# Attention in a hybrid block: 32-row score products, one PSUM bank per head, and the causal mask of the weights left to GpSimd

**Trace summary.** How to read it: one execution, slowest core, us unless ns; L and a number is a source line. 1 busy time by engine, 2 the same in 40 slices (tenths; PEclk the granted TensorE clock), 3 DMA queues, 4 the chain that set the end, 5 groups by cost and what they waited for, 6 DMA issues and landing times.

```text
span 115.9 us, 2333 instructions; the slowest of 8 cores (113.6 to 115.9 us)
## 1 busy us (share of the span) xinstructions
PE 105.1 (91%) x817; PEld 88.3 (76%) x817; DVE 79.3 (68%) x225; ACT 79.9 (69%) x178; POOL 46.2 (40%) x70
## 2 busy tenths in 40 slices
PE   0279989999999999999999879999989999999991
PEld 0148868977799999999853546666649999999991
DVE  2537069978468646999765689871673895897781
ACT  2540677586879999999435895777177897777720
POOL 6269208999302888999200176444000000000000
DMA  2988006786173055000000000000000007500001
GB/s 49 142 229 313 8 0 191 229 270 221 31 209 127 9 158 204 0 3 6 0 0 0 0 3 0 6 0 0 6 0 0 0 3 156 214 0 0 0 0 45
DMA packets 2939, 8.20 MB, mean 71 GB/s; under 512 B 592, under 2 KB 1008, under 8 KB 2928
## 3 DMA queue, kind: packets, MB, share of 16 engines
q1 hardware_dynamic: 2624, 7.80, 22.3%
q10 hardware_dynamic: 304, 0.27, 1.3%
HBM read 7.91 MB, written 0.15 MB: 70 GB/s over the span
## 4 chain that ended last, share of the span: by engine, by line
PE 77%; DVE 8%; ACT 5%; DMA 5%; issue 2%; DVEq 1%; ACTq 1%; POOL 0%
PE PS L862 8%; PE PS L896 8%; PE PS L867 7%; PE PS L897 7%; PE PS L898 7%; PE PS L863 7%; DMA front_s<-front_w 5%; PE PS L712 3%; PE PS L965 3%; PE PS L1069 3%; PE PS L1050 2%; PE PS L1040 2%; PE PS L732 1%; PE PS L1015 1%; PE PS L694 1%
## 5 line engine op out<-in xcount | busy, mean ns | idle before, releaser
L1300 DVE TENSOR_TENSOR h_lo<-PS,h_hi 128x512 fp32r<-128x512 f32 x34 | 23.2, 686 | 9.9 <-ACT PS L563 9.5
L345 POOL TENSOR_TENSOR w_lo<-raw,w_hi 128x512 fp32r<-128x512 f32 x18 | 22.8, 1294 | 13.5 <-ACT w_hi L490 13.5
L562 ACT ACTIVATE h_hi<-PS 128x512 fp32r<-128x512 f32 (+1 forms) x38 | 22.4, 590 | 4.6 <-PE PS L867 4.6
L563 ACT ACTIVATE PS<-PS 128x512 f32<-128x512 f32 x34 | 20.9, 615 | 0.0
L862 PE MATMUL PS<-XH,w_hi 128*128 128x256 f32 x72 | 20.4, 285 | 0.5 <-DVE XH L1292 0.4
L896 PE MATMUL PS<-h_hi,w_hi 128*128 128x256 f32 x72 | 20.4, 283 | 0.0
L867 PE MATMUL PS<-XL,w_hi 128*128 128x256 f32 x72 | 20.3, 281 | 0.0
L897 PE MATMUL PS<-h_hi,w_lo 128*128 128x256 f32 x72 | 20.2, 280 | 0.0
L898 PE MATMUL PS<-h_lo,w_hi 128*128 128x256 f32 x72 | 20.1, 280 | 0.0
L863 PE MATMUL PS<-XH,w_lo 128*128 128x256 f32 x72 | 20.0, 279 | 0.0
L862 PEld LDWEIGHTS PS<-XH,w_hi 128*128 128x128 f32 x72 | 13.5, 188 | 0.8 <-DVE XH L1292 0.8
(11 more groups left out here) (230 smaller groups left out, 203.3 us busy)
## 6 DMA issues: line engine op xcount, KB each, us to landing
raw<-moe_w SPq DMA_DIRECT2D x9, 512.0 KB, 4.8
gates_b<-gates_d SPq DMA_DIRECT2D x2, 768.0 KB, 5.4
mamba_s<-mamba_w SPq DMA_DIRECT2D x1, 662.0 KB, 6.3
gates_b<-gates_d SPq DMA_DIRECT2D x2, 256.0 KB, 3.8
front_s<-front_w SPq DMA_DIRECT2D x1, 131.0 KB, 3.7
front_s<-front_w ACTq DMA_DIRECT2D x1, 131.0 KB, 5.3
X<-x SPq DMA_DIRECT2D x1, 64.0 KB, 2.2
X<-x ACTq DMA_DIRECT2D x1, 64.0 KB, 2.9
```

The costliest lines, as they stand in the source:

```text
L345: pool.tensor_tensor(w_lo[:, k, part, :], raw[:, k, part, :], w_hi[:, k, part, :].bitcast(F32), ALU.subtract).then_inc(s_w_lo, 1)
L562: act.activation(h_hi[:, n % RING, cols], PS[:, n % RING, cols], ACT.Silu)
L563: act.activation(whole(n, cols), PS[:, n % RING, cols], ACT.Silu).then_inc(m_hi[m], 1)
L1300: dve.tensor_tensor(h_lo[:, n % RING, cols], whole(n, cols), h_hi[:, n % RING, cols].bitcast(F32), ALU.subtract).then_inc(m_lo[m], 1)
```

**Timings so far.**

- time, median of 3 runs: 117.44 us (117.04 to 117.69)
- the profiled execution: 117.61 us, span of its slowest core 115.9 us (cores 113.6 to 115.9)
- granted TensorE clock: 1.00 on all cores
- busy over the span: PE 105.1, ACT 79.9, DVE 79.3, POOL 46.2 us
- busy from 68 to 82 us of the span (14.00 us): PE 13.84, ACT 10.23, DVE 9.10, POOL 6.94 us
- on the chain of waits, from 64.17 to 82.28 us: transposes of keys and queries, then products without a gap from 67.67 us to the last transposes of the result

**Reference program.**

```python
q = concat([rms_norm(q_c), rms_norm(q_c) @ W_QR.T])        # per head, width 16
k = concat([rms_norm(k_c), xh @ W_KR.T])
scores = einsum('bhqd,bhkd->bhqk', q, k) * HD ** -0.5
causal = triu(full((t, t), -inf), k=1)
attn = softmax(scores + causal, axis=-1)
ctx = einsum('bhqk,bhkd->bhqd', attn, v_c)
out = einsum('bhtd,od->bhto', ctx, W_O)
```

**Modification.**

`k_z` goes, and with it the copies that fill it and the memset that clears it: the keys are copied once, whole, to `k_t`. Each product takes one head's 32 rows (`strip(j)`) and writes to that head's own PSUM bank, 384 columns of it (the block of future keys that would be all zero is not computed). The maxima come in two pairs of heads, each with a mask of 384 columns per head, and DVE reduces each pair in two parts. The exponential of a group comes in three units (two heads, one, one) over banks in rotation. GpSimd zeroes the future keys head by head in both diagonal blocks, for all four groups, and also writes the two parts of the maxima into the padded queries; no mask is added to the second scores. The value products of each group have a bank of their own, DVE copies out groups 0 to 2, and the order on PE is new. A mask tensor and its fill go as well.

In the diff, context is kept where it helps, and "..." stands for lines left out, also within a block of removed lines that stands in the kernel above.

```diff
-        mask_ts = sb("mask_ts", [P, 4, P], BF16)
-        mask_st = sb("mask_st", [P, 4, P], BF16)
+        mask_ts = sb("mask_ts", [P, BLOCKS, P], BF16)
...
-        k_z = sb("k_z", [P, NG, HG, T], F32R, stack=attn)
-        k_t = sb("k_t", [P, NG, T], stack=attn)
-        neg_max = sb("neg_max", [P, NG, C, HG], stack=attn)
+        k_t = sb("k_t", [P, NG, T], F32R, stack=attn)
+        neg_max = sb("neg_max", [P, NG, HG, C], stack=attn)
...
-        def m_banks(g):
...
+        M_BANKS = ((0, 1), (6, 7))
+        E_UNITS = (((0, 1), (3, 4)), ((2,), (5,)), ((3,), (3,)),
+                   ((0, 1), (4, 5)), ((2,), (3,)), ((3,), (4,)),
+                   ((2,), (5,)), ((3,), (3,)), ((0, 1), (4, 5)),
+                   ((2,), (3,)), ((0, 1), (4, 5)), ((3,), (3,)))
+        NU = len(E_UNITS) // NG
+        O_BANKS = (0, 1, 6, 7)
+        def strip(j):
+            return slice(SLOT * j, SLOT * (j + 1))
+        def causal(blocks):
+            return blocks.rearrange("p (k t) -> p k t", k=BLOCKS)[:, 0:BLOCKS:2, :]
...
-                pool.memset(k_z[:, :, :, :].bitcast(F32), 0.0).then_inc(s_pads, 1)
                 for pad in (q_pad, k_pad, v_pad):
                     pool.memset(pad[:, :, :, :], 0.0).then_inc(s_pads, 1)
-                pool.wait_ge(s_pads, 4)
+                pool.wait_ge(s_pads, 3)
...
-            def keys_apart(g, heads_):
-
+            def maxima_apart(g):
+                maxima = neg_max[:, g, :, :].rearrange("p j c -> p c j")
+                nm_hi, nm_lo = (q_pad[:, C * g:C * (g + 1), :, 3 * HD + a] for a in range(2))
+                pool.wait_ge(s_max, 4 * (g + 1))
+                pool.tensor_copy(nm_hi.bitcast(F32R), maxima).then_inc(s_nm, 1)
+                pool.wait_ge(s_nm, 2 * g + 1)
+                pool.tensor_tensor(nm_lo.bitcast(F32R), maxima, nm_hi, ALU.subtract).then_inc(s_nm, 1)
+            def hide_future(u):
+                g, heads_ = u // NU, E_UNITS[u][0]
+                pool.wait_ge(s_exp, u + 1)
                 for j in heads_:
-                    lanes = slice(SLOT * j, SLOT * (j + 1))
...
+                    seen = causal(probs[:, g % 3, j, :])
+                    pool.affine_select(out=seen, in_=seen, compare_op=ALU.is_ge, fill=0.0, base=0, pattern=[[0, C], [1, P]],
                                        channel_multiplier=-1).then_inc(s_seen, 1)
...
             query_low(1)
             pool.wait_ge(s_qlo, 2)
-            pool.wait_ge(s_kt1, 1)
...
+            maxima_apart(0)
+            maxima_apart(1)
+            hide_future(0)
+            hide_future(1)
+            maxima_apart(2)
+            hide_future(2)
+            hide_future(3)
+            maxima_apart(3)
+            for u in range(4, NU * NG):
+                hide_future(u)
...
                 def turned_keys(g):
-                    act.wait_ge(s_kt_ps, 1)
...
+                    act.wait_ge(s_kt_ps, g + 1)
+                    act.copy(k_t[:, g, :], PS[:, (4, 7)[g], 0:T]).then_inc(s_kt, 1)
                 def turned_queries(g):
-                    act.wait_ge(s_qt_ps, 1)
-                    act.copy(q_t[:, 0, g, :], PS[:, 7, g * T:(g + 1) * T]).then_inc(s_qt, 1)
+                    act.wait_ge(s_qt_ps, g + 1)
+                    act.copy(q_t[:, 0, g, :], PS[:, (5, 6)[g], 0:T]).then_inc(s_qt, 1)
                 def queries_out(g):
                     act.wait_ge(s_q2_ps, g + 1)
-                    act.copy(q_t[:, 1, g, :], PS[:, 3, 0:T]).then_inc(s_q2, 1)
...
+                    act.copy(q_t[:, 1, g, :], PS[:, 2, 0:T]).then_inc(s_q2, 1)
+                def weights(u):
+                    g, (heads_, banks) = u // NU, E_UNITS[u]
+                    act.wait_ge(s_e_ps, u + 1)
+                    act.activation(probs[:, g % 3, heads_[0]:heads_[-1] + 1, :],
+                                   PS[:, banks[0]:banks[-1] + 1, 0:DEC],
+                                   ACT.Exp).then_inc(s_exp, 1)
...
                 turned_keys(0)
                 turned_queries(0)
                 turned_keys(1)
+                turned_queries(1)
                 key_high(1)
                 query_high(1)
                 value_columns(1)
-                act.wait_ge(s_kz_d, 2)
...
+                act.wait_ge(s_kt_ps, 3)
                 act.copy(k_t[:, 2:NG, :], PS[:, 5, :].rearrange("p (g t) -> p g t", g=2)).then_inc(s_kt, 1)
-                act.wait_ge(s_qt_ps, 2)
...
+                act.wait_ge(s_qt_ps, 3)
+                act.copy(q_t[:, 0, 2:NG, :], PS[:, 4, :].rearrange("p (g t) -> p g t", g=2)).then_inc(s_qt, 1)
                 queries_out(0)
                 for g in range(NG):
-                    if g >= 2:
-                        values_out(g - 2)
-                    wide_, narrow = e_banks(g)
                     if g >= 3:
                         act.wait_ge(s_pv, g - 2)
-                    act.wait_ge(s_e_ps, 2 * g + 1)
-                    act.activation(probs[:, g % 3, :, 0:T], PS[:, wide_:wide_ + 2, :].rearrange("p k (j t) -> p (k j) t", j=2),
-                                   ACT.Exp).then_inc(s_exp, 1)
+                    weights(NU * g)
+                    weights(NU * g + 1)
                     if g + 1 < NG - 1:
                         queries_out(g + 1)
-                    act.wait_ge(s_e_ps, 2 * g + 2)
...
+                    weights(NU * g + 2)
+                act.wait_ge(s_pv, NG)
+                act.copy(o_t[:, NG - 1, :], PS[:, O_BANKS[NG - 1], 0:T]).then_inc(s_ot, 1)
...
-                def first_mask(g):
...
+                def maxima(g, pair):
+                    if g >= 1:
+                        pe.wait_ge(s_max, 4 * (g - 1) + 2 * (pair + 1))
+                    elif pair == 0:
+                        pe.wait_ge(s_v, 1)
+                    if g == 0 and pair == 1:
+                        pe.wait_ge(s_kt, 2)
+                        pe.wait_ge(s_qt, 2)
+                    heads_ = (2 * pair, 2 * pair + 1)
+                    banks = M_BANKS[pair]
+                    for b in banks:
+                        pe.matmul(PS[:, b, 0:DEC], ident_b[:, :], mask_ts[:, :, :].rearrange("p k t -> p (k t)"), start=True, stop=False)
+                    pe.wait_ge(s_kt, min(g, 2) + 1)
                     pe.wait_ge(s_qt, min(g, 2) + 1)
-                    pe.matmul(PS[:, narrow, :].rearrange("p (j t) -> p j t", j=HG), q_t[:, 0, g, 0:P], k_z[:, g, :, 0:P],
...
+                    for j, b in zip(heads_, banks):
+                        pe.matmul(PS[:, b, 0:P], q_t[strip(j), 0, g, 0:P], k_t[strip(j), g, 0:P], start=False, stop=False)
+                    for j, b in zip(heads_, banks):
+                        mm = pe.matmul(PS[:, b, P:DEC], q_t[strip(j), 0, g, P:T], k_t[strip(j), g, :], start=False, stop=True)
                     mm.then_inc(s_m_ps, 1)
                 def queries_less_max(g):
@@ -1021,111 +984,92 @@
                     if g >= 1:
                         pe.wait_ge(s_q2, g)
                     else:
+                        pe.wait_ge(s_v, 2)
+                    turn_pad(q_pad, 2, 0, g).then_inc(s_q2_ps, 1)
+                def scores(u):
+                    g, (heads_, banks) = u // NU, E_UNITS[u]
+                    if g < NG - 1:
+                        pe.wait_ge(s_q2, g + 1)
+                    else:
+                        pe.wait_ge(s_q2_d, 1)
+                    if u >= 2:
+                        pe.wait_ge(s_exp, u - 1)
+                    else:
+                        pe.wait_ge(s_v, 2)
+                        pe.wait_ge(s_kt, 3)
                         pe.wait_ge(s_qt, 3)
-                    turn_pad(q_pad, 3, 0, g).then_inc(s_q2_ps, 1)
...
+                    for j, b in zip(heads_, banks):
+                        pe.matmul(PS[:, b, 0:T], k_t[strip(j), g, 0:P], q_t[strip(j), 1, g, :], start=True, stop=False)
+                    for j, b in zip(heads_, banks):
+                        mm = pe.matmul(PS[:, b, T:DEC], k_t[strip(j), g, P:T], q_t[strip(j), 1, g, P:T], start=False,
+                                       stop=True)
                     mm.then_inc(s_e_ps, 1)
-                    if 0 < g < NG - 1:
...
                 def values(g):
-                    if 0 < g < NG - 1:
-                        pe.wait_ge(s_ot, g)
+                    pe.wait_ge(s_max, 4 * NG - 2 if g < 2 else 4 * NG)
+                    pe.wait_ge(s_seen, HG * (g + 1))
                     for c in range(C):
-                        if g < NG - 1:
...
                         for j in range(HG):
-                            strip = slice(SLOT * j, SLOT * (j + 1))
-                            mm = pe.matmul(PS[strip, o_bank(g), c * P:T], v_pad[:, C * g + c, j, :],
+                            mm = pe.matmul(PS[strip(j), O_BANKS[g], c * P:T], v_pad[:, C * g + c, j, :],
                                            probs[:, g % 3, j, c * T:c * P + T], start=c == 0, stop=c == C - 1)
                     mm.then_inc(s_pv, 1)
-                def turn_keys(half):
...
+                pe.wait_ge(s_klo_d, 1)
```

(184 more changed lines are left out.)

70 lines of the change are left out of this document (2 added, 68 removed).

**Predicted.** TensorE, busy 13.84 of 14.00 us, set the attention's end, with ACT and POOL next to bind. Last value products at about 81.2 us instead of 81.7 made it 0.5 us faster: 116.9 us, between 115.6 and 118.4 us.

**Effect.** Run time went up by 1.8%.

The changed kernel is slower: 120.58 us median of 5 runs against 117.69 us, and by the comparison of the undisturbed runs the ratio to the kernel before is 1.018, with a 95% interval of 1.0106 to 1.0253. The profiled execution took 119.14 us with a span of 117.4 us (before 117.61 and 115.9), at a granted clock of 0.999 to 1.0 on all cores.

The account below looks back on a forecast made before the run.

Parts of the forecast that it names:

- the work of TensorE: Attention, 68 to 82 us: if score products overlap, TensorE loses some 2 us or more of work; masks about the same.
- The row that the overlap was read from: Profile row: products over 32 rows, 16 records of 327 ns, fit into 1.1 us, so two or more ran at once.
- The start: Start of the kernel: gains about 0.5 us as the casts into k_z go; first exponential about 0.6 us earlier.
- The other engines: Attention: exponentials 0.81 and 0.49 us, selects about 0.4 us each, DVE's reductions 2.2 us a group for 1.9.
- The end: Last value products wait some 0.4 us for a select and half their last piece no longer hides: about 0.8 us lost.
- The way to the other side: Slower case (0.25): 32-row products do not overlap, or selects cost 0.5 us or more, POOL running late; about 118.3 us.

**Why the prediction was wrong.**

**The measured outcome and its cause.** The change made the kernel 1.8% slower (1.0106 to 1.0253 as a ratio), where 116.9 us for 117.44 us was forecast. The main cause is that TensorE, which never waited in the last stretch of the attention before, now waits there for the selects that the change gave to GpSimd. In the profiled executions the whole loss lies in the last stretch of the attention, from the end of the first value products to the transposes of the result: 6.47 us for 4.90 us, the same on all eight cores, 1.57 us. TensorE's work there did not grow (4.77 us in a window of 6.60 us, for 4.98 us in 4.98 us); it waited 1.8 us, of which 1.5 us for GpSimd's selects and 0.3 us for an exponential. Moving the scores of the last head ahead of the value products of the third group took 0.42 us off this stretch, giving the last group's mask back to TensorE 0.09 us, and both together 0.76 us, with a ratio of 1.0114 (1.0084 to 1.0144) in place of 1.018. With both, 0.33 us of waiting was left of 1.8 us, but the masks and the rest brought TensorE's work from 4.7 to 5.45 us.

**What the rest is.** With both edits 0.8 us stays over the kernel before: 0.33 us of it is the wait for an exponential, and 0.47 us is work of TensorE, 5.45 us for 4.98 us. By the pieces of the two chains of waits, 0.17 us of that are the scores (one head alone stands at 0.37 us, where four heads took 1.02 us before), 0.19 us the masks of the last scores, four products for three before, and 0.11 us the value products. This is read from the chains; no run took one of the three away. With one more score unit put ahead of the first value products, to take away the 0.33 us, another wait arose, for a copy of the queries: the time from the transposes of the keys to those of the result was 18.35 us on cores at full clock, for 18.16 us, the clock fell on four cores, and the kernel took 122.10 us.

**The step that failed first: the work of TensorE.** The prediction let neighbouring 32-row products run at once, took 2 us or more from TensorE's work for it, and put the masks at about the same in sum. Measured from the transposes of the keys to those of the result, TensorE's busy time went from 16.73 us, 0.59 us of it filler products in a wait, to 16.94 us. The overlap is real: with all products in one strip of rows, a pair's four products took 0.64 us, with two strips 0.42 us. But it only paid for what the change had added. The kernel before made a group's maxima in five products, one of which covered all four heads with a single weight load; the new one needs eight, each with a load, and masks of 384 columns per head. For the last group, the maxima with their masks went from 0.21 + 0.23 + 0.23 + 0.43 = 1.10 us on the chain to two pairs of 0.43 + 0.42 us, 1.70 us, and 0.42 us of this growth is masks; the scores of each of the first two groups fell from some 1.1 us to about 0.7 us. The masks have 6144 columns in all for 5120 before, those of the last scores included. The row that the overlap was read from, 16 records of 327 ns in 1.1 us, does not show it by itself: the value products, over all 128 rows, have 32 records of 388 ns in 2.5 us. In the 10 us up to the end of the first value products TensorE was busy 9.85 us for 9.22 us. So TensorE still set the pace there, which leaving out the masks of the maxima showed: the stretch from the transposes of the keys to that point took 11.4 to 11.6 us on four of eight cores instead of 12.45, although the clock fell near its end.

**The start.** 0.5 us was to be gained by dropping the copies that spread the keys. The 0.6 us that TensorE waited there for GpSimd did go, but the added work took it all: the first value products ended only 0.09 us earlier, counted from the transposes of the keys, and the first exponential began 0.36 us earlier where 0.6 us was forecast.

**The other engines.** They were right to a few per cent: exponentials of 0.81 and 0.49 us forecast and 0.809 and 0.489 us measured, selects of 0.4 and 0.407 us, reductions of 2.2 us a group forecast and 2 x (0.425 + 0.680) = 2.2 us measured.

**The end.** The loss there was put at 0.8 us: one select and the half of the value products that no longer hides. Both came, but the order was missed. In TensorE's order the scores of the last head stood behind value products that waited 0.39 us for selects and then ran for 0.8 us, so ScalarE sat idle for 0.64 us ahead of the last exponential; with these scores moved forward the stretch was 0.42 us shorter. The last exponential ended 17.5 us after the transposes of the keys, for 17.0 us before, where the forecast had it 1.4 us earlier; the last value products ended at 83.2 us, not at 81.2.

**The way to the other side.** For a slower kernel the prediction named the right place, selects that end late, with a time of 118.3 us, but for reasons that were not so: the strips did overlap and a select cost 0.407 us. The selects were late because their exponentials were.

**The clock.** It was not thought of. In the profiled executions it held on all cores, so the 1.3% between them (119.14 us for 117.61 us) is not the clock's. In two further executions of the changed kernel (120.58 and 119.02 us), four of the eight cores had a mean granted clock of 0.985 or 0.971, where the cores of the kernel before had 1.0. How much of the 1.8% this is was not separated. The change also takes out two filler products (128x512, in the diff within the lines left out), which the kernel before ran while TensorE waited, at 65.60 us of its span; whether the clock falls for want of them was not tested. With only the last head's scores moved forward, two cores fell from 2.4 to 1.2 GHz for 3.4 us each: one at 78.5 us of the span, behind 2 us in which TensorE was busy for 1.84, which cost it 0.65 us, and one at 80.0 us, behind 1.70 and 1.54 of 2 us, which cost it 1.0 us. With the mask of the last group on TensorE, alone or with the moved scores, no core fell below a mean of 0.998; with one more score unit ahead of the first value products, four fell for 10.2 us.

**What to carry to other kernels.**

When a step moves to an engine that was off the path, look at who stands behind it in the in-order queue of the busy engine: here value products that waited for a select held up the scores, the exponential and the next select. Count weight loads and mask columns before counting on an overlap of narrow products: one product over four heads took 0.23 us of the chain here, and two overlapping ones over two of the heads 0.25 us. Put the late work of an in-order engine so that what feeds others goes before what waits for others, and check after each move that no other producer, here a copy of the queries, has become the wait.

**What the runs showed of the hardware.**

- Narrow products over different strips of rows overlapped more on TensorE than those over the same strip: 0.42 us and 0.64 us for two products of 128 and two of 256 columns, and two weight loads in 0.18 and 0.29 us.
- The clock can fall while TensorE is busy all the time: with all score products over one strip of 32 rows the trace has TensorE busy 2.00 of 2 us from 68 to 74 us, and yet the granted clock fell from 1.00 to 0.50 at about 73.3 us, and on every other core at some point. What the engine did before it fell was narrow products, transposes and masks without a gap.
- Without the masks of the maxima the clock stood at 0.50 for 13.6 to 20.5 us on every core, and the kernel took 122.02 us, although it had some 3.4 us less of mask products (eight pairs of 0.43 us). With them it was at 1.00.
- A small mask is not free: a bf16 product of 256 columns stood at 0.21 to 0.23 us on the chain for one bank, 0.33 us for two banks.
